# A hybrid transformer block in one launch: each part's first batch is normalised before the part begins

### What does this kernel compute?

```python
# x: (4, 512, 512) float32; layernorm over the last axis, no weights
x = x + attn_a(layernorm(x), Wq, Wk, Wv, Wo)   # 16 heads of 128, 4 key heads: causal softmax
                                               # attention and gated linear attention, averaged
x = x + ffn(layernorm(x), w1, w2, w3)
x = x + attn_b(layernorm(x), ...)              # 16 heads of 128, softmax over all 512 keys
x = x + ffn(layernorm(x), w1, w2, w3)

def ffn(x, w1, w2, w3):                        # w1, w2: (1408, 512), w3: (512, 1408)
    quant = lambda w: clip(round(w / (mean(abs(w)) + 1e-8)), -1, 1)
    return (sigmoid(x @ quant(w1).T) * (x @ quant(w2).T)) @ quant(w3).T

def attn_b(x, wq_codes, wq_scales, bq, ...):   # the same for k, v and o
    w = codes * repeat(scales, 32, axis=0)     # for each of the four weights
    q, k, v = x @ wq + bq, x @ wk + bk, x @ wv + bv
    return softmax(q @ k.T / sqrt(128)) @ v @ wo + bo
```

### What does the change do?

The first batch's normalised input now has a buffer that outlives a part (xt0): attention a fills it for feed-forward 1, feed-forward 1 for attention b, attention b for feed-forward 2, each between its last matmuls. Attention b's first weights are fetched, scaled and split during feed-forward 1, as are its biases (class PairWeights). The feed-forward's weights of its first 128 features stay on chip in w0, where attention a makes them last; attention b uses a part of w0 for its own weights and reads it back from DRAM near its end. In attention b the value projection of the first step moves ahead of its first scores. Attention a's making of the ternary weights uses one buffer fewer and another order.

```diff
@@ module, ffn_phase @@
-W_PARTS = ((0,), (1, 2), (3, 4, 5, 6), (7, 8, 9, 10))
+W_PARTS = ((1,), (2,), (3, 4), (5, 6, 7), (8, 9, 10))
...
+        xt = list(zip(g.xt0, ph.both("xt", [P, KC, BLK])))
...
+        AHEAD = B - 1 if last else B
+        norm = Norm(ph, g.eps, AHEAD * TPB)
+        b_x, b_n, b_acc = g.banks[0:3], g.banks[3], g.banks[4:8]
...
         def place(i):
-            b, t = divmod(i, TPB)
-            return [x[:, b % 2, :, t * P:(t + 1) * P] for x in (xt_hi, xt_lo)]
+            b, t = divmod(i + TPB, TPB)
+            return [x[b % 2][:, :, t * P:(t + 1) * P] for x in xt]
+        def tile_of(i):
+            return x_tile(g, (i + TPB) % TILES)
+        def w_of(n, m):
+            return g.w0[:, n * HID:(n + 1) * HID] if m == 0 else wt[:, (n * (FC - 1) + m - 1) * HID:(n * (FC - 1) + m) * HID]
...
-                        sp.dma_start(f32(wt[:, cols]), w_dram[:, cols]).then_inc(s_w[n, k].sem, 16)
+                        to = slice((n * (FC - 1) + ms[0] - 1) * HID, (n * (FC - 1) + ms[-1]) * HID)
+                        sp.dma_start(f32(wt[:, to]), w_dram[:, cols]).then_inc(s_w[n, k].sem, 16)
                 if not last:
+                    opening.fetch_biases(sp)
+                    opening.fetch(sp, 0)
...
+            @block.gpsimd
+            def _(po):
+                if not last:
+                    opening.scale(po, 0)
+                    opening.low(po, 0, 2)
+                    opening.low(po, 0, 3)
...
-                    if b == 0:
+                    if b == 0 and m > 0:
...
-                for i in range(TPB):
-                    norm.turn(pe, i, norm_bank(i), g.ident)
...
-                    if TPB < m <= 2 * TPB and b + 1 < B:
-                        n = (b + 1) * TPB + m - TPB - 1
+                    if TPB < m <= 2 * TPB and b < AHEAD:
+                        n = b * TPB + m - TPB - 1
                         pe.wait_ge(norm.s_lo.sem, norm.s_lo.at(n - 1))
-                        norm.turn(pe, n, norm_bank(n), g.ident)
+                        if b == B - 1:
+                            pe.wait_ge(opening.s_bcol.sem, 1)
+                        norm.turn(pe, n, b_n, g.ident)
+                    if b == B - 1 and m == 2 and not last:
+                        opening.turn_biases(pe, b_n)
                 outer(CHUNKS - 1)
...
-                norm.deviations(ac, 0)
-                for i in range(TPB):
-                    norm.high(ac, i, norm_bank(i), place(i)[0])
...
+                    if b == B - 1 and m < 4 and not last:
+                        opening.high(ac, 0, m)
...
-                for i in range(TPB):
-                    norm.statistics(ve, i, x_tile(g, i))
-                norm.inverse(ve, 0)
-                norm.normalise(ve, 0, x_tile(g, 0))
-                for i in range(TPB):
-                    if i + 1 < TPB:
-                        norm.normalise(ve, i + 1, x_tile(g, i + 1))
-                    norm.low(ve, i, norm_bank(i), place(i)[1], place(i)[0])
...
-                            norm.statistics(ve, n0 + m, x_tile(g, n0 + m))
+                            ve.wait_ge(s_add.sem, s_add.at(b + 1 - B, m))
+                            norm.statistics(ve, n0 + m, tile_of(n0 + m))
...
+                    if b == B - 1 and not last:
+                        if m in (2, 3):
+                            opening.low(ve, 0, m - 2)
+                        if m == 4:
+                            opening.columns(ve, b_n)
...
@@ attention_a_phase @@
+        wq, wkv, wo = g.xt0, both("wkv", [P, KC, 2 * D]), both("wo", [P, GRP, HID])
...
+        z_raw, z_out = sb("z_raw", [P, 3, HID]), g.w0[:, :].rearrange("p (i d) -> p i d", i=3)
         norm = Norm(ph, g.eps, TILES)
-        z_raw, z_out = sb("z_raw", [P, 3, HID]), sb("z_out", [P, 2, HID])
-        z_minus, z_tern = sb("z_minus", [P, HID], BF16), sb("z_tern", [P, 2, HID], BF16)
+        norm_out = Norm(ph, g.eps, TPB, xn=grow, name="out")
+        z_tern = sb("z_tern", [P, 2, HID], BF16)
...
+        order = [j for j in range(PIECES) if j % FC > 0] + [j for j in range(PIECES) if j % FC == 0]
...
-                    po.wait_ge(s_ztern.sem, s_ztern.at(j - 1))
-                    po.tensor_scalar(z_minus[:, :], z_raw[:, i % 3, :], z_below[:, n:n + 1], 1.0, ALU.is_lt,
+                    po.wait_ge(s_ztw.sem, s_ztw.at(j - 2))
+                    po.tensor_scalar(z_tern[:, j % 2, :], z_raw[:, i % 3, :], z_below[:, n:n + 1], 1.0, ALU.is_lt,
...
+                def turn_out(t):
+                    pe.wait_ge(*t_free("f", t))
+                    norm_out.turn(pe, t, t_bank("f", t), g.ident)
...
+                    if s == S:
+                        turn_out(2)
                     if has(s - 1):
                         project_out(s - 1, (0, 1))
                     if has(s + 1):
                         turn_gated(s + 1)
+                    if s == S - 1:
+                        turn_out(0)
+                    if s == S:
+                        turn_out(3)
                     if has(s - 1):
                         project_out(s - 1, (2, 3))
+                    if s == S - 1:
+                        turn_out(1)
...
+                    if s == S - 1:
+                        high_out(0)
+                        high_out(1)
+                    if s == S:
+                        high_out(2)
+                        high_out(3)
...
+                    if s == S - 2:
+                        norm_out.deviations(ac, 0)
...
+                def measure_out(t):
+                    ve.wait_ge(s_add.sem, s_add.at(S - TILES + t))
+                    norm_out.statistics(ve, t, x_tile(g, t))
+                def normalise_out(t):
+                    if t == 0:
+                        norm_out.inverse(ve, 0)
+                        ve.wait_ge(s_qg.sem, s_qg.end)
+                    norm_out.normalise(ve, t, x_tile(g, t))
+                def low_out(t):
+                    norm_out.low(ve, t, t_bank("f", t), *(x[:, :, t * P:(t + 1) * P] for x in g.xt0[::-1]))
...
-                    ve.wait_ge(s_ztw.sem, s_ztw.at(j - 2))
                     ve.scalar_tensor_tensor(out=z_tern[:, j % 2, :], in0=z_raw[:, i % 3, :], scalar=z_above[:, n:n + 1],
-                                            in1=z_minus[:, :], op0=ALU.is_gt, op1=ALU.subtract).then_inc(s_ztern.sem)
+                                            in1=z_tern[:, j % 2, :], op0=ALU.is_gt, op1=ALU.subtract).then_inc(s_ztern.sem)
...
+                    if s == S:
+                        low_out(2)
+                        low_out(3)
...
+                    if s == S - 1:
+                        normalise_out(0)
+                        normalise_out(1)
+                        low_out(0)
+                        normalise_out(2)
                     if has(s - 1):
                         join(s - 1)
+                    if s == S - 1:
+                        low_out(1)
+                        normalise_out(3)
...
+                    if 0 <= s - (S - 6) < TPB:
+                        measure_out(s - (S - 6))
...
@@ class PairWeights (new) @@
+class PairWeights:
...
+        self.hi = [high[:, n, :] for n in range(4)]
+        self.lo = [g.w0[:, 0:KC * self.PW]] + [low[:, n, :] for n in range(3)]
...
+    def fetch(self, sp, p):
...
+            sp.wait_ge(lo.sem, lo.at(p - 1, n))
+            sp.dma_start(self.raw[:, n, :].rearrange("p (k n) -> p k n", k=k), codes).then_inc(self.s_raw[n].sem, 16)
...
+    def scale(self, po, p):
+        for n in range(4):
+            po.wait_ge(self.s_raw[n].sem, self.s_raw[n].at(p))
+            for h in range(2):
+                part = self.raw[:, n, self.half(h)]
+                po.wait_ge(self.s_sc_in[h].sem, self.s_sc_in[h].at(p, n, P // BLOCK - 1))
+                po.tensor_tensor(part, part, self.sc[:, self.half(h)], ALU.mult).then_inc(self.s_mul.sem)
+    def high(self, ac, p, n):
+        ac.wait_ge(self.s_mul.sem, self.s_mul.at(p, n, 1))
+        ac.activation(self.hi[n], self.raw[:, n, :], ACT.Copy).then_inc(self.s_whi.sem)
+    def low(self, eng, p, n):
+        done = self.s_wlo_qk if n < 2 else self.s_wlo_vo
+        eng.wait_ge(self.s_whi.sem, self.s_whi.at(p, n))
+        eng.tensor_tensor(self.lo[n], self.raw[:, n, :], f32(self.hi[n]), ALU.subtract).then_inc(done.sem)
+    def turn_biases(self, pe, bank):
+        for n in range(3):
+            pe.wait_ge(self.s_bias[n].sem, 16)
+            pe.transpose(bank[:, n * HEADS:(n + 1) * HEADS], self.rows[:, n, :],
+                         self.g.ident[0:HEADS, 0:HEADS]).then_inc(self.s_bt.sem)
+    def columns(self, ve, bank):
+        ve.wait_ge(self.s_bt.sem, 3)
+        ve.tensor_copy(self.bcol[:, :, :], bank[:, 0:3 * HEADS].rearrange("p (n h) -> p n h", n=3)).then_inc(self.s_bcol.sem)
...
@@ attention_b_phase @@
+def attention_b_phase(nc, g, a, pair, w_dram):
...
+        xn = pair.sc[:, :].rearrange("p (i d) -> p i d", i=2)
+        norm, norm_out = Norm(ph, g.eps, TILES - TPB, xn=xn), Norm(ph, g.eps, TPB, xn=xn, name="out")
...
```

(161 more changed lines are left out.)

214 lines of the change are left out of this document (106 added, 108 removed).

### Where does the old version spend its time?

The page is one execution under the profiler, slowest core; times in us unless marked ns, Lnnn a source line. Parts: engine busy times, 40 slices in busy tenths (PEclk is TensorE's granted clock), DMA queues, the critical chain, the costliest instruction groups (busy, mean ns, idle before and its releaser), DMA issues. The chain is left out here.

```text
span 2960.3 us, 45086 instructions
## 1 busy us (share of the span) xinstructions
PE 2777.7 (94%) x15401; PEld 2353.4 (79%) x15401; DVE 1863.6 (63%) x3781; ACT 1389.0 (47%) x3417; POOL 795.4 (27%) x725
## 2 busy tenths in 40 slices
PE   6899899999999998999689999999999999998999
PEld 5688788777877876887578888888888888886887
DVE  6677767777666774443566666666666676665443
ACT  5676656665555663332344444444444444443332
POOL 2455666666655650000302101010102020000000
PEclk8999999999999999999799999999999999999999
DMA  5333222322232203000202111010202020003000
GB/s 181 105 128 123 97 79 83 111 86 86 96 103 95 90 22 118 1 0 8 61 1 72 36 22 36 22 36 12 47 1 58 1 58 1 1 1 118 15 15 29
DMA packets 92721, 166.79 MB, mean 56 GB/s; under 512 B 10016, under 2 KB 50512, under 8 KB 90960
## 3 DMA queue, kind: packets, MB, share of 16 engines
q1 hardware_dynamic: 92496, 163.91, 17.8%
HBM read 142.63 MB, written 21.23 MB: 55 GB/s over the span
## 5 line engine op out<-in xcount | busy, mean ns | idle before, releaser
L1652 ACT ACTIVATE ab_prob<-psum,ab_ng 128x512 f32<-128x512 f32 x256 | 176.3, 689 | 220.0 <-DVE ab_ng L1746 216.7
L1473 POOL TENSOR_TENSOR ab_w_lo<-ab_w_raw,ab_w_hi 128x1024 fp32r<-128x1024 f32 x16 | 40.2, 2514 | 788.2 <-ACT ab_w_hi L1628 788.2
L1658 ACT ACTIVATE ab_pt_hi<-psum 128x512 fp32r<-128x512 f32 x256 | 139.3, 596 | 186.5 <-PE psum L1538 186.4
L84 PE MATMUL psum<-ab_xt_hi,ab_w_hi 128*128 128x512 f32 x512 | 204.7, 400 | 9.7 <-DVE ab_xt_lo L149 4.5
L296 DVE TENSOR_TENSOR ffn_hid<-ffn_gate,psum 128x512 f32<-128x512 f32 x88 | 60.6, 688 | 230.7 <-PE psum L84 228.5
L84 PE MATMUL psum<-ab_xt_hi,ab_w_lo 128*128 128x512 f32 x512 | 203.6, 398 | 0.0
L84 PE MATMUL psum<-ab_xt_lo,ab_w_hi 128*128 128x512 f32 x512 | 202.4, 395 | 0.0
L629 POOL TENSOR_SCALAR aa_prob<-aa_prob,aa_ri 128x128 f32<-128x128 f32 (+3 forms) x256 | 137.0, 547 | 230.5 <-DVE aa_ri L1188 230.5
L84 PE MATMUL psum<-aa_wq_hi,aa_xs 128*128 128x512 f32 x512 | 195.0, 426 | 0.6 <-DVE aa_wq_lo L1103 0.5
L1760 DVE TENSOR_TENSOR ab_pt_lo<-psum,ab_pt_hi 128x512 fp32r<-128x512 f32 x256 | 164.6, 684 | 46.2 <-ACT ab_pt_hi L1658 46.0
L1468 POOL TENSOR_TENSOR ab_w_raw<-ab_w_raw,ab_w_sc 128x512 f32<-128x512 f32 x64 | 84.1, 1318 | 388.0 <-DMA ab_w_sc<-in_wq_scales 288.7
(11 more groups left out here) (250 smaller groups left out, 8838.0 us busy)
## 6 DMA issues: line engine op xcount, KB each, us to landing
aa_xs<-xt_dram SPq DMA_DIRECT2D x112, 512.0 KB, 4.0
aa_z_raw<-in_w SPq DMA_DIRECT2D x66, 256.0 KB, 4.1
w_dram<-aa_z_out SPq DMA_DIRECT2D x33, 256.0 KB, 4.6
xt_dram<-aa_xs SPq DMA_DIRECT2D x16, 512.0 KB, 3.8
wt_a<-w_dram SPq DMA_DIRECT2D x6, 1024.0 KB, 14.8
wt_b<-w_dram SPq DMA_DIRECT2D x6, 1024.0 KB, 13.6
aa_stage<-in_Wo SPq DMA_DIRECT2D x16, 256.0 KB, 2.6
ab_w_raw<-in_wq_codes SPq DMA_DIRECT2D x8, 512.0 KB, 3.5
```

The lines of the kernel that those rows point to most:

```text
L84: ins = pe.matmul(out, lhs, rhs, start=fresh and n == 0, stop=n == len(terms) - 1, skip_group_check=True)
L1473: po.tensor_tensor(w2[1][:, n, :], w_raw[:, n, :], f32(w2[0][:, n, :]), ALU.subtract).then_inc(s_wlo_vo.sem)
L1652: ac.activation(prob[:, t % 2, :], b_sc[t % 2][:, :], ACT.Exp, bias=ng[:, t:t + 1], scale=SCALE, accum_out=rs[:, t:t + 1]).then_inc(s_exp.sem)
L1658: ac.activation(pt[0][:, :, t * P:(t + 1) * P], b_t[t % 2][:, :].rearrange("p (j t) -> p j t", j=TPB), ACT.Copy).then_inc(s_thi.sem)
```

### How fast was the old version?

| what | value |
|---|---|
| median of 3 runs | 2961.86 us (2960.09 to 2965.08) |
| the profiled execution's own time / its span | 2962.09 us / 2960.3 us |
| TensorE busy, VectorE, ScalarE, GpSimd | 94%, 63%, 47%, 27% of the span |
| TensorE busy and granted clock, 1140 to 1160 us (feed-forward 1 begins) | 13.53 of 20 us, 0.66 |
| 1160 to 1180 us (inside it) | 20.00 of 20 us, 1.00 |
| 1399 to 1417 us (attention b begins) | 5.08 of 18 us, 0.56 |
| 1417 to 1440 us | 15.52 of 23 us, 0.75 |
| 2692 to 2708 us (feed-forward 2 begins) | 7.40 of 16 us, 0.69 |

### Faster or slower?

The edit saved 1.4% of the run time.

The changed kernel takes 2919.73 us (median of 4 runs, 2916.7 to 2921.31) against 2960.98 us before: a ratio of 0.9859, 95% interval [0.9847, 0.9871], 41.3 us less. Its profiled execution took 2916.7 us, with a span of 2914.9 us.

The account below looks back on a forecast made before the run. TensorE was taken to bound the kernel, without idle time inside a part and standing still at the three handoffs. The terms 8 + 23 - 2 + 8 + 1 = 38 us less gave 2924 us, range 2912 to 2940.

Parts of the forecast that it names:

- Into feed-forward 1: Handoff from attention a: first matmul about 3 us after the last, 10 us less, 2 given back for normalising: 8 us.
- Into attention b: Handoff and first step, 44 us: 13 for matmuls, about 3 barrier, 3 to 5 lower clock and softmax stay; 23 us less.
- Inside feed-forward 1: Four more tiles turned in feed-forward 1 cost it back about 2 us.
- Into feed-forward 2: Handoff from attention b: about 5 of the 12.7 us gap stay, for two tiles turned and split late; 8 us less.
- The clock: After the standstills: shorter ones spare some of the half clock that follows each, 2 us a time; 1 us in all.
- The rival: Attention a: shared ternary buffer holds up each of 33 pieces over 1.2 us, 40 us; about 2964, up to 2975; slower 0.03.

### Why was the prediction right?

**The cause.** The change took 41.3 us off the 2961.0, and what the traces can place of them comes from TensorE's standstills at the three handoffs, from one part to the next, most from the one into attention b. There the time from the feed-forward's last matmul to the end of the first projections, values and scores fell from 43.8 to 14.9 us. When attention b's first weights were made late again (and its first step put back into its old order, which alone changed nothing in the times), the kernel took 2947.9 us and 28 of the 41 us were gone. With its first batch alone normalised late it took 2929.6 us, with feed-forward 1's 2925.6 us, with feed-forward 2's 2930.1 us. The 95% intervals of these last three ratios still hold the changed kernel's, so what each is worth rests on one trace each: 12.2, 6.7 and 9.6 us at the handoff in question.

**The sum.** The prediction was 38 us: 8 for the handoff into feed-forward 1, 23 for the one into attention b, 8 for the one into feed-forward 2, 1 for the clock, less 2 for four more tiles turned inside feed-forward 1. The whole comes out nearer than its terms, which is luck in part: the handoff into attention b gave 6 us more than forecast, while attention a's end, the inside of feed-forward 1, attention b's body and its last steps gave back more than was allowed for. The forecast also took TensorE to work without idle time inside a part. It does not: of its 183 idle us before, 38 lie at the three handoffs, 103 in attention a and 36 in attention b. The change leaves those others alone, so the sum did not suffer.

- **Into feed-forward 1: 8 forecast, 6.6 measured.** The gap fell from 13.4 to 2.6 us, as forecast. Attention a's end was to give back 2 us and gave back 4: from the last split of its state to its last matmul it takes 23.8 instead of 19.6 us. The new square root of the deviations stands in ScalarE's queue ahead of a split (`aa_pt_hi`) that TensorE's next work hangs on by way of VectorE (`aa_pt_lo`), and it needs another table. ScalarE's timeline in the changed kernel shows it:

```profile
1114.84 0.20 ACT L1016 ACTIVATION_READ_ACCUMULATOR aa_prob<-psum,aa_mx 128x1 f32 x1
1115.06 1.28 ACT L121 ACT_TABLE_LOAD   x1
1116.35 0.30 ACT L121 ACTIVATE aa_out_sd<-aa_out_mv,g_eps 128x4 f32<-128x4 f32 x1
1116.56 0.58 ACT L1042 ACTIVATE aa_o_hi<-psum 128x512 fp32r<-128x512 f32 x1
1117.03 0.86 ACT L1024 ACTIVATE aa_pt_hi<-psum 128x384 fp32r<-128x384 f32 x2
```

  TensorE's wait behind it is 2.45 us, and 1.10 us in the kernel whose attention a has no such square root. The square root was not moved by itself; this is read from the order of the rows. Behind the wait seven matmuls ran at the half clock, at a pace of 0.43 instead of 0.23 us; with the old order put back into attention b, an execution with the same wait (2.43 us) kept the full clock there and took 23.1 us. The Trainium skill, "ScalarE: Activation LUTs", section "What ACT_TABLE_LOAD costs", gives 1283 ns for the load, and the trace agrees with 1.28 us; the drain of about 1380 ns that it adds is not seen here: the load begins 0.02 us behind the instruction before it, and the next activation starts 1.29 us after the load's start.

- **Into attention b: 23 forecast, 28.9 measured.** This is the term that was mis-sized. Of the 44 us the prediction kept 13 for the matmuls, 3 for the barrier and 3 to 5 for a lower clock and for a softmax no longer covered. The barrier took 2.2, and the last 3 to 5 did not come: the 30 matmuls of 512 columns and 48 of 256 took 12.7 us without a wait and with a granted clock of 1.00. The standstill ahead of them, 2.24 us, left the clock at 2.4 GHz; with a batch normalised late TensorE stood for most of 14 us, and the clock was at 1.2 GHz when it started. The new order of values and scores, which the prediction charged for, made no difference to the time: 2920.1 us with the old order put back, 2919.7 with the new. The prediction took the handoff as one block; the runs split it. The weights are the longer chain: one product follows the other on GpSimd as the scales come in, and with them late again the first projection waited 15.3 us and the values' weights were split only 33 us after the first fetch (1395.2 to 1427.7 us). The input's chain ends earlier, but with it late alone the first projection still came only 13.8 us after the feed-forward's last matmul. Early input gains only once the weights are early too, which is why 13 us hang on the weights alone and 12 more on both.

- **Inside feed-forward 1: 2 forecast as a cost, 3.5 measured.** From its first to its last matmul it takes 251.9 instead of 248.4 us. With attention b's first batch normalised late it does not turn the four tiles and took 250.0 us, so they cost 1.9, as forecast. With the making of attention b's weights taken out of it, it took 252.0 us, so that work is free there. The other 1.6 us are not assigned. The clock at its start adds to the spread: with all four tiles turned and no matmul at the half clock there it took 250.4 us in one execution.

- **Into feed-forward 2: 8 forecast, 8.3 measured** from attention b's last split output to the first matmul (19.4 to 11.1 us). The prediction left 5 of the 12.7 us between the last projection and the first matmul standing; 3.6 stayed. Two us were given back just before, in attention b's last four steps, where the statistics of the first batch now lie, so that 6.4 us are left in all; with the statistics taken out again only 0.9 of the two came back.

- **The clock: 1 forecast in all, not settled.** Feed-forward 2 became 2.2 us shorter in the profiled execution (252.8 to 250.6), which did not start it at the half clock. That is chance in part: in three other kernels with the batch early, TensorE started it near the half clock (granted 0.50 to 0.56) again, and it took 251.9 to 252.1 us.

**The rival.** The case for a slower kernel was that the shared ternary buffer holds up attention a by over 1.2 us a piece. No trace shows that: attention a's body took 1041.6 to 1046.0 us in six traces with the new buffers, and 1048.6 and 1042.0 in two with the old.

**Open.** Between landmarks that both traces have, the stretches behind attention a make 37 us and the medians differ by 41; attention a alone moves by 7 us between executions, so the remainder is not assigned. Attention b's body, from its first split output to that of step 59 of its 64 steps, is 3.4 us longer in the changed kernel's trace, 2.3 of them in its first six steps. The order of the first step goes with most of it: with the old order put back the body took 1150.3 us, in the changed kernel 1153.3, in the kernel before 1149.9 with the old order and 1149.9 with the new. Why the new order lengthens it only with the weights early was not taken apart.

### What carries over to other kernels?

Where a kernel runs in parts, look at what the bottleneck engine waits for between the last work of one and the first of the next: here clearing three such places gave about 41 of 2961 us, though the engine was 94% busy. When two chains start together at such a place, find which ends last for each piece of work, and move both: here the shorter one alone gained 1.5 us at that place, less than it cost in the part in front. Work put into the last steps of the part in front is not free where that part drains: here TensorE's wait behind a square root and its table load grew by 1.35 us.

### What did the runs show of the hardware that was not expected?

- Behind a standstill of 2.2 to 2.8 us the granted clock can be at either level. Into attention b (2.23 to 2.30 us) it was 1.00 in all four traces with input and weights early. Into feed-forward 1 it was 1.00 behind 2.58 us in one trace and 0.50 from the first matmul on behind 2.58 us in another; in the changed kernel's trace it fell four matmuls after the start (granted 0.62 from 1138 to 1141 us). Into feed-forward 2 it was 1.00 behind 2.73 us there, and 0.50 behind 2.74 us with the old order put back into attention b:

```profile
2663.62 0.77 PE L84 MATMUL psum<-g_xt_hi,g_w 128*128 128x512 f32 x1 [2.74 <-PEq L68]
```

  At the handoffs with longer standstills, from 12.7 us on, TensorE always started again at the half clock. The Trainium skill, "TensorE: Matmul & The Clock Gate", section "Wait — 56ns, not 53.3ns?", gives 426.7 ns between matmuls of 512 columns at 1.2 GHz and 215.7 at 2.4; the traces show 0.43 us, which agrees, and 0.23 us, slightly more than the page's figure; the traces decide.
- The same instructions of attention a took 1048.6 and 1042.0 us in two executions. Against each other their landmarks shift in jumps of 1 to 3 us, either way.
- With attention b's weights late, eight scale fetches occupied the issuing queue for 3.78 us, 0.47 each; the other three groups of eight took 4.94, 4.65 and 6.11 us, so the 32 fetches took 19.5 us of it.
